# Main loop by a table of tiles: local pairs over 64 steps, a ring of twelve slots, splits from the banks

## The chip, the core and the metric

The kernel runs on one core of a Trainium2 chip. The metric is the device time of one execution in microseconds (us). The core has TensorE (PE, matmuls, which write into eight PSUM banks), VectorE (DVE), ScalarE (ACT), GpSimd (POOL), and SyncE (SP), whose queue issues all DMAs here. Each engine works through its own instructions in order, and engines wait for one another by semaphores.

## What is computed

For 32 sequences of 512 tokens x 256 features (fp32), an attention layer with LoRA, a layer norm, and then a block that has local attention, a router that picks tokens, and heavy attention over the picked ones.

```python
Q, K, V = (x @ W.T + b + 2 * (x @ A.T @ B.T) for q, k, v)      # 16 heads of 16
attn = softmax(Q K^T / 4); out = lora_linear(attn V, Wo, ...)   # + x, layer norm -> x1
local_attn(ln(x1)): 8 heads of 64, windows of 64 tokens, each sees its own and both neighbours
route(x1): 50 iterations, top_k -> 128 query tokens, 256 key tokens
heavy_attn(rms(chosen)): 8 heads of 64;  result scattered back, added, layer norm
```

## The kernel before

The kernel has three parts that follow one another: the main loop, the router, and the heavy attention. The change touches only the main loop, `run(phases)`, and buffers that it uses.

The main loop has one **phase** per sequence and is a software pipeline over sequences. A full phase does five pieces of work for five different sequences at once: `load` (queries and keys of sequence p+2), `next` (first scores of p+1, for the softmax maximum), `cur` (second scores, exponentials and values of p), `prev` (output projection, norm, local attention of p-1) and `tail` (end of the local attention of p-2). A phase has 64 **steps** (m, k) = 16 x 4, numbered 4m + k here. Python loops over the same steps write each engine's instruction list, so an engine's order is fixed by the step at which a piece of work is written, and within a step by the code.

At each even step there is one unit u = step/2 of the large attention (32 per phase). PE makes two matmuls of the second scores into banks 2 and 3 (L875) and two of the first scores into banks 0 and 1 (L888). ACT takes the exponential of banks 2 and 3 (L536, 1024 columns). DVE takes the row maximum of banks 0 and 1 (L634, 1024 columns). PE's next second scores wait for ACT's exponential, and its next first scores wait for DVE's maximum. At every fourth step (k = 1) PE makes the values of the unit pair before (L742), and after each four of those ACT copies the result out (L527, `heads_out`).

All other PE work is in **tiles**. A tile is a group of PE instructions that fills one of banks 5, 6 and 7 in rotation, and is then taken out by ACT or DVE (table `TAKEN_BY`). A tile waits until the tile three places before it in the rotation has been taken:

```python
def bank(f, name):
    return PS[:, 5 + at[f, name] % 3, :]
...
if place >= 3:
    pe.wait_ge(*at_place(place - 3))
```

The tiles are: `tok` (transpose of attention output, L758; DVE divides, L659/L660), `aT` (L762), `y` (output projection, L767; DVE adds x, L670), `qk` (queries and keys, L773; ACT to `qk32`, L563), `v` (L778), `rt` (router scores, L783), `xl` (transposed norm output, L787; ACT L571 and then L574, DVE L702), `lp` 0 to 11 (local queries, keys, values; L196 to L198), `S` 0 to 15 (local scores, two tiles are written together; DVE maximum L642 to L645, ACT exponentials L552), `T` 0 to 15 (transposed local probabilities, L839; even ones taken by ACT L585, odd ones by DVE L686), `O` 0 to 3 (local values, L850; ACT L587), `lz` (local output projection, L858; DVE L689), and `mx` (transposed maxima, L753; DVE L625/L626 to `shift`). `T` and `O` of a head pair need the local probabilities divided by their sums: DVE takes reciprocals (L696), POOL multiplies (L510/L513).

`tiles_of(m, k, has)` gives the tiles of a step by rules. Local attention sits in steps 26 to 61 in a period of eight steps per pair of heads: at 0 and 4 an `S` pair, at 1, 3, 5 and 6 the `T` of the pair of heads before, at 7 its `O`. The layer norm of `prev` is at DVE steps 8 (statistics, L707/L710), 10 (L716) and 11, where DVE also does eight reductions for the router one after the other (L723).

Queries and keys are kept as a high part and a low part. POOL makes both from `qk32` (`split`, L476 and L479) into `parts`, SP writes these to DRAM (L397) and reads them back in stacked form (`stack`, L381, 12 DMAs per group of four heads) into `qs` and `ks`, of which there are two sets of eight slots.

## Time and profile before

| | |
|---|---|
| median of 3 runs | 5180.9 us (5175.0 to 5187.3) |
| profiled execution, own time | 5163.9 us |
| its span | 5162.2 us |
| main loop, first to last `x` added to the bias on POOL (32 times) | 230.6 to 3993.3 us |
| PE, DVE, ACT, POOL busy in the span | 85%, 59%, 50%, 25% |

A busy time of PE is the union of matmuls whose ends are modelled. An idle gap in the rows is shown in brackets with the engine and line that ended it.

### The profile page before, as it was taken

To read this page: it belongs to the slowest core of one execution; us is meant where nothing else is said; L and a number is where in the kernel's file an instruction comes from. 1 tells how busy PE (TensorE), PEld (TensorE's weight loads), DVE (VectorE), ACT (ScalarE), POOL (GpSimd) and SP (SyncE) were. 2 spreads that over 40 slices of the span, in tenths; PEclk is the share of its full clock that TensorE was granted. 3 is DMA by queue.
4 is the path that set the end of the run, shared out by engine and by line. 5 is a ranking of instruction groups with operands and counts; after the bars stand their busy time and mean duration, and the time that the engine had idled before them with its cause. 6 is when DMAs were issued, how large, how long until landed. Compare 5 with 4: busy or idle time off the path is not lost. (4 is left out here: it accounts for less than half of the span.)

```text
span 5162.2 us, 77232 instructions
## 1 busy us (share of the span) xinstructions
PE 4411.3 (85%) x27192; PEld 2722.3 (53%) x27192; DVE 3055.0 (59%) x6178; ACT 2560.2 (50%) x5404; POOL 1282.5 (25%) x1361
## 2 busy tenths in 40 slices
PE   3799999898989999999889999999988506999998
PEld 1355555455555555555455555555554305888887
DVE  4665666656665665656665656665563355666666
ACT  0455555555555555555555555555556332444443
POOL 1122222222222222222222222222212102444443
PEclk7899999999999999999999999999999758999998
DMA  3211111111211111211122111112100002222221
GB/s 110 82 60 63 58 58 58 63 64 61 64 59 58 59 59 63 67 58 58 62 67 66 59 63 58 58 59 65 60 26 17 14 0 64 72 72 72 72 72 58
DMA packets 192660, 307.37 MB, mean 60 GB/s; under 512 B 40416, under 2 KB 80288, under 8 KB 192288
## 3 DMA queue, kind: packets, MB, share of 16 engines
q1 hardware_dynamic: 192288, 302.48, 18.2%
q8 instruction: 225, 3.69, 0.3%
q14 instruction: 147, 1.20, 0.1%
HBM read 182.52 MB, written 117.70 MB: 58 GB/s over the span
## 5 line engine op out<-in xcount | busy, mean ns | idle before, releaser
L634 DVE TENSOR_REDUCE nmax<-PS 128x2 f32<-128x1024 f32 x1024 | 1252.9, 1224 | 836.9 <-PE PS L888 829.3
L536 ACT ACTIVATE probs<-PS 128x1024 f32<-128x1024 f32 x1024 | 1050.5, 1026 | 691.7 <-PE PS L875 686.5
L875 PE MATMUL PS<-qs,ks 50*128 50x512 f32 x2048 | 528.2, 512 | 158.4 <-ACT probs L536 157.6
L888 PE MATMUL PS<-ks,qs 48*128 48x512 f32 x2048 | 448.7, 433 | 189.7 <-DVE nmax L634 170.8
L510 POOL TENSOR_TENSOR pl_own<-pl_own,recl 128x768 f32<-128x768 f32 x192 | 281.6, 1467 | 1317.6 <-DVE recl L696 1317.6
L742 PE MATMUL PS<-probs,vx 128*17 128x512 f32 x4096 | 551.5, 611 | 0.0
L875 PEld LDWEIGHTS PS<-qs,ks 50*128 50x128 f32 x2048 | 195.7, 188 | 495.6 <-issue 256.7
L552 ACT ACTIVATE pl_own<-PS,nml 128x256 f32<-128x256 f32 (+1 forms) x768 | 333.6, 446 | 135.0 <-DVE nml L645 69.5
L888 PEld LDWEIGHTS PS<-ks,qs 48*128 48x128 f32 x2048 | 206.7, 198 | 228.9 <-DVE nmax L634 201.6
L839 PE MATMUL PS<-ident,pl_own 128*128 128x128 f32 x1344 | 245.0, 302 | 50.2 <-ACT xn L552 28.9
L1229 ACT ACTIVATE ph<-PS,nmh 128x257 f32<-128x257 f32 x256 | 118.3, 475 | 313.8 <-DVE nmh L1260 313.8
L839 PEld LDWEIGHTS PS<-ident,pl_own 128*128 128x128 f32 x1344 | 149.1, 148 | 222.2 <-ACT xn L552 112.2
L850 PEld LDWEIGHTS PS<-qk,vl 128*64 128x64 f32 x2560 | 188.9, 141 | 143.2 <-ACT qk L585 74.7
L196 PE MATMUL PS<-xlT,wl 128*128 128x512 f32 x512 | 223.9, 437 | 18.4 <-DVE xlT L702 18.4
L850 PE MATMUL PS<-qk,vl 128*64 128x256 f32 (+3 forms) x2560 | 230.7, 327 | 10.0 <-DVE qk L686 3.6
L858 PE MATMUL PS<-wlo,qkl 128*128 128x256 f32 x1024 | 234.6, 382 | 0.8 <-ACT qkl L587 0.8
L510 POOL TENSOR_TENSOR xn<-xn,recl 128x768 f32<-128x768 f32 x64 | 93.8, 1466 | 568.8 <-DVE recl L696 568.8
L485 POOL TENSOR_TENSOR xn<-xn,b_o 128x1024 f32<-128x1024 f32 x32 | 75.6, 2364 | 628.7 <-DMA xn<-in_x_dram 628.7
L817 PE MATMUL PS<-qkl 64*128 64x256 f32 x1536 | 214.5, 383 | 0.0
L858 PEld LDWEIGHTS PS<-wlo,qkl 128*128 128x128 f32 x1024 | 189.5, 190 | 35.0 <-DVE x L689 10.9
L577 ACT ACTIVATE qkl<-PS 128x512 f32<-128x512 f32 x128 | 76.5, 598 | 256.2 <-PE PS L198 256.1
L198 PE MATMUL PS<-xlT,wl 128*128 128x512 f32 x512 | 202.1, 395 | 0.0
(231 smaller groups left out, 9029.7 us busy)
## 6 DMA issues: line engine op xcount, KB each, us to landing
parts_d<-parts SPq DMA_DIRECT2D x256, 256.0 KB, 2.0
qs<-parts_d SPq DMA_DIRECT2D x768, 64.0 KB, 2.2
ks<-parts_d SPq DMA_DIRECT2D x768, 64.0 KB, 2.2
xT_s<-in_xT_dram SPq DMA_DIRECT2D x32, 512.0 KB, 3.6
xn<-in_x_dram SPq DMA_DIRECT2D x32, 512.0 KB, 3.6
norm_d<-xn SPq DMA_DIRECT2D x32, 512.0 KB, 2.6
light_d<-x SPq DMA_DIRECT2D x32, 512.0 KB, 2.9
norm<-norm_d SPq DMA_DIRECT2D x32, 512.0 KB, 4.8
```

Of the source, the lines that this page charges most:

```text
L196: nc.tensor.matmul(out_, a(LO), b(HI), start=start, stop=False)
L510: nc.gpsimd.tensor_tensor(wide, wide, recl[:, h, 0:3].rearrange("p (j a) -> p j a", a=1) .broadcast_to([P, 3, 2 * P]), ALU.mult).then_inc( ...
L536: nc.scalar.activation(probs[:, 2 * (n % 3):2 * (n % 3) + 2, :], PS[:, 2:4, :], ACT.Exp).then_inc(s_p, 1)
L552: ins = nc.scalar.activation(to[:, 2 * P * j:2 * P * j + wide], b[:, 2 * P * (j % 2):2 * P * (j % 2) + wide], ACT.Exp, bias=nml[:, h, j:j ...
L634: nc.vector.reduce_max(top[:, u // 2 % 4, u % 2, :], PS[:, 0:2, :], AX.X, negate=True).then_inc(s_max, 1)
L742: ins = nc.tensor.matmul(PS[32 * r:32 * r + W1, PV_BANK, :], vx[par][:, t, 4 * hg + r, :], probs[:, 2 * ((32 * curs + 2 * m + r // 2) % 3) ...
L817: ins = nc.tensor.matmul(into[r][:, at_], q[r][:, j * P - WIN:j * P + WIN], k[r][:, (j - 1) * P:(j + 1) * P], start=False, stop=True, skip ...
L839: ins = nc.tensor.transpose(b[:, at_ * P:(at_ + 1) * P], piece, ident[:, :])
L850: ins = nc.tensor.matmul(b[D2 * r:D2 * r + D2, first:last], vl[:, kb, D2 * (2 * n + r):D2 * (2 * n + r + 1)], pTl[:, from_:from_ + last - ...
L858: ins = nc.tensor.matmul(b[:, E * (t % 2):E * (t % 2) + E], alT[:, m, t * P:(t + 1) * P], wlo[:, m, :], start=m == 0, stop=m == M2 - 1)
L875: ins = nc.tensor.matmul(PS[:, 2 + a, :], ks[par][rows, slot, t * P:(t + 1) * P], qs[par][rows, slot, :], start=True, stop=True)
L888: ins = nc.tensor.matmul(PS[:, a, :], qs[1 - par][rows, slot, t * P:(t + 1) * P], ks[1 - par][rows, slot, :], start=True, stop=True)
```

## The change

The rules of `tiles_of` are replaced by a table `ORDER` from steps to tiles. The pairs of heads of the local attention are spread: their `S` pairs now stand at steps 26, 30, 38, 42, 50, 54, 58 and 62, and the last head pair's `T 12` to `T 15` and `O 3` go to steps 2 to 7 of the next phase (piece `tail`). `lz` becomes four tiles of one token block each (before two of two), at steps 11 to 15. `qk` goes from steps 4, 7, 9, 10 to 17, 19, 28, 32; `v` from 11 and 16 to 44 and 56; `xl` from 14 and 15 to 18. On DVE the statistics go to step 10, the normalization to 13, and the eight reductions for the router are spread one to a step over 16 to 23.

The splits no longer pass through `qk32` and POOL. ACT writes the high part from the bank, then DVE writes the low part from the same bank. `qs` and `ks` become one set of twelve slots, used as a ring (`ring`), so `stack` of a group is issued when the group that held its slots is done. `y`, `z` and `x1` become a double buffer `x1s`; the local probabilities `pls`, their transposes `pTl` and the local output `alT` get buffers of their own.

```diff
-    "qk": lambda name: BY_ACT,
+    "qk": lambda name: BY_DVE,
+ORDER = {
+    "tail": {2: ("T 12",), 3: ("T 13",), 4: ("T 14",), 5: ("T 15",), 7: ("O 3",),
+             11: ("lz 0",), 13: ("lz 1",), 14: ("lz 2",), 15: ("lz 3",)},
...
 def tiles_of(m, k, has):
+    return [name for piece in ORDER if piece in has for name in ORDER[piece].get(4 * m + k, ())]
+def ring(batch, group):
+    return 2 * ((G1 * batch + group) % 6)
...
+                    nc.vector.tensor_scalar(w_q[:, :, :], w_q[:, :, :], D1 ** -0.5, None, ALU.mult).then_inc(s_ready, 1)
...
-            qk32 = sb1("qk32", [P, 2 * C, S])
-            qs = [sb1(f"qs{n}", [P, H1 // 2, S], F32R) for n in range(2)]
-            ks = [sb1(f"ks{n}", [P, H1 // 2, S], F32R) for n in range(2)]
+            pTl = sb1("pTl", [P, 4 * HALF])
+            qs = sb1("qs", [P, 12, S], F32R); ks = sb1("ks", [P, 12, S], F32R)
...
-            pl_own = sb1("pl_own", [P, 3, 2 * HALF])
+            pls = sb1("pls", [P, 4, 2 * HALF]); alT = sb1("alT", [P, M2, S])
...
 # SyncE, order in a phase
+ stack(p + 1, 1); x; stack(p + 1, 2) after 8 units; write_parts(0); light_d; write_parts(1); shifts(0);
+ route_d; write_parts(2); norm_d; stack(p + 1, 3) after 16 units; write_parts(3); shifts(1);
+ stack(p + 2, 0) after 24 units; shifts(2); xT; shifts(3)
...
 # GpSimd
-                                link(nc.gpsimd.tensor_copy(parts[:, 0, :], q))
-                                link(nc.gpsimd.tensor_tensor(parts[:, 1, :], q, parts[:, 0, :], ALU.subtract))
+                            if "tail" in has:
+                                divide(prevs - 1, (6, 7))
...
+                                divide(prevs, range(6))
 # ScalarE
+                                        if kind == "qk":
+                                            act.wait_ge(c_full, full(f, name))
+                                            if 4 * loads + n:
+                                                act.wait_ge(s_parts[0], 16 * (4 * loads + n))
...
+                                            nc.scalar.activation(parts[:, 0, :], b, ACT.Identity,
+                                                                 bias=(b_q, b_k)[n // C][:, n % C:n % C + 1]).then_inc(s_qhi, 1)
 # VectorE
+                                        elif kind == "qk":
+                                            dve.wait_ge(s_qhi, 4 * loads + n + 1)
...
+                                            ins = nc.vector.scalar_tensor_tensor(
+                                                out=parts[:, 1, :], in0=b, scalar=(b_q, b_k)[n // C][:, n % C:n % C + 1],
+                                                in1=parts[:, 0, :], op0=ALU.add, op1=ALU.subtract)
...
-                                    if "prev" in has and 4 * m + k in (32, 40, 48, 56):
+                                    if ("prev" in has and 4 * m + k in (33, 45, 57)) or ("tail" in has and 4 * m + k == 1):
+                                        n = {33: 0, 45: 1, 57: 2, 1: 3}[4 * m + k]
...
-                                    if "prev" in has and (m, k) == (2, 3):
+                                    if "prev" in has and 16 <= 4 * m + k < 16 + 2 * T:
+                                        r, t = divmod(4 * m + k - 16, T)
```

How the order changes at three places. **The start of a phase on PE**, from the first scores on (L875/L888 before, L861/L873 after; `tok` is L758 before and L743 after; `lz` is L858 before; `T` is L825 after, L727 are values). Before:

```order
L875 MATMUL PS<-qs,ks 128x512 x2
L888 MATMUL PS<-ks,qs 128x512 x2
L758 MATMUL PS<-ident,oT 128x128 x4
L858 MATMUL PS<-wlo,qkl 128x256 x8
L758 MATMUL PS<-ident,oT 128x128 x4
L875 MATMUL PS<-qs,ks 128x512 x2
L888 MATMUL PS<-ks,qs 128x512 x2
```

And now:

```order
L861 MATMUL PS<-qs,ks 128x512 x2
L873 MATMUL PS<-ks,qs 128x512 x2
L743 MATMUL PS<-ident,oT 128x128 x4
L861 MATMUL PS<-qs,ks 128x512 x2
L873 MATMUL PS<-ks,qs 128x512 x2
L825 MATMUL PS<-ident,pls 128x128 x4
L743 MATMUL PS<-ident,oT 128x128 x4
L825 MATMUL PS<-ident,pls 128x128 x3
```

The projection `lz` has left the first two units, and the transposes `T 12` and `T 13` stand behind the second unit's scores.

**The router's reductions on DVE** (L723 before, L709 after; L673 and L670 take `v` and `y`; after, L659 takes `qk`, L608/L609 `mx`, L689 is the low part of `xl`, and L634 or L617 is the maximum of a unit). Before:

```order
L634 TENSOR_REDUCE nmax<-PS 128x2
L716 TENSOR_SCALAR x<-x,mv,sc 128x256 x4
L673 TENSOR_TENSOR vx<-PS,b_v 128x32x16
L723 ISA qkl,rs<-x,rt 128x256
L723 ISA rs 128x1
L723 ISA qkl,rs<-x,rt 128x256
L723 ISA rs 128x1
```

Now, steps 17 to 20:

```order
L659 SCALAR_TENSOR_TENSOR parts<-PS,b_q,parts 128x512
L608 CAST shift<-PS 16x128
L609 TENSOR_TENSOR shift<-PS,shift 16x128
L709 ISA qkl,rs<-x1s,rt 128x256
L709 ISA rs 128x1
L617 TENSOR_REDUCE nmax<-PS 128x2
L709 ISA qkl,rs<-x1s,rt 128x256
L709 ISA rs 128x1
L659 SCALAR_TENSOR_TENSOR parts<-PS,b_q,parts 128x512
L709 ISA qkl,rs<-x1s,rt 128x256
L709 ISA rs 128x1
L617 TENSOR_REDUCE nmax<-PS 128x2
```

The eight reductions no longer stand together ahead of one maximum; one stands at each step, with the low parts of `qk` and the `mx` copies between them.

**The same steps on PE**, steps 16 to 21 (L758 is `qk`, L738 `mx`, L772 `xl`, L727 values):

```order
L727 MATMUL PS<-probs,vx 17x512 x4
L758 MATMUL PS<-xT_s,w_q 128x512 x2
L738 MATMUL PS<-ident,nmax 16x128
L861 MATMUL PS<-qs,ks 128x512 x2
L873 MATMUL PS<-ks,qs 128x512 x2
L772 MATMUL PS<-ident,xn 128x128 x8
L758 MATMUL PS<-xT_s,w_q 128x512 x2
L861 MATMUL PS<-qs,ks 128x512 x2
L873 MATMUL PS<-ks,qs 128x512 x2
L727 MATMUL PS<-probs,vx 17x512 x4
L861 MATMUL PS<-qs,ks 128x512 x2
L873 MATMUL PS<-ks,qs 128x512 x2
```

Two units stand almost alone on PE between the second `qk` and the first `lp`, where before (steps 12 to 15) there were the values, two units and `xl`.

## Rows read from the trace of the kernel before

**Rows 1.** The page, section 1: busy time, share of span, instructions

```profile
PE 4411.3 (85%) x27192; PEld 2722.3 (53%) x27192; DVE 3055.0 (59%) x6178; ACT 2560.2 (50%) x5404; POOL 1282.5 (25%) x1361
```

**Rows 2.** Bias add of `x`, one per phase: min/median/max ns, first to last start

```profile
L485 POOL TENSOR_TENSOR xn<-xn,b_o x32: 2354/2362/2383, 230.6 to 3993.3; 128x1024 f32<-128x1024 f32 x32
```

**Rows 3.** Busy by stretch: 1000 us of the loop, then one phase up to step 57

```profile
core 0: us, PE busy (x) PEld busy (x) DVE busy (x) ACT busy (x) POOL busy (x), PEclk, DMA share, GB/s
1000.00:2000.00 1000.00, 908.01 (x5508) 508.95 (x5508) 599.63 (x1019) 544.71 (x1113) 232.87 (x264) 0.95 0.19 61
...
1439.69:1470.50 30.81, 30.67 (x152) 18.23 (x148) 16.89 (x34) 11.23 (x15) 7.39 (x10) 1.00 0.20 61
1470.50:1486.20 15.70, 10.70 (x43) 6.35 (x39) 9.31 (x20) 6.04 (x10) 7.43 (x7) 0.67 0.47 168
1486.20:1514.81 28.61, 28.61 (x157) 16.09 (x156) 16.80 (x23) 17.06 (x36) 0.20 (x1) 1.00 0.05 20
1514.81:1555.88 41.07, 35.15 (x272) 18.11 (x272) 25.64 (x43) 27.55 (x70) 13.47 (x15) 0.92 0.21 59
```

**Rows 4.** Timeline, steps 12 to 15: start, length, engine, line, [idle before]

```profile
1470.67 1.52 DVE L723 CUSTOM_DVE_ANT_0 qkl<-x,rt 128x256 f32<-128x256 f32 x1
1472.12 0.41 DVE L723 CUSTOM_DVE_ANT_0 qkl<-x,rt 128x256 f32<-128x256 f32 x1
...
1474.25 1.21 DVE L634 TENSOR_REDUCE nmax<-PS 128x2 f32<-128x1024 f32 x1
...
1475.52 0.80 PE L888 MATMUL PS<-ks,qs 48*128 48x512 f32 x2 [4.52 <-DVE nmax L634]
```

**Rows 5.** Timeline, steps 33 to 41: reciprocal to transpose, and an `S` pair

```profile
1514.34 0.19 DVE L696 RECIPROCAL recl<-suml 128x8 f32<-128x8 f32 x1
...
1514.61 1.47 POOL L510 TENSOR_TENSOR pl_own<-pl_own,recl 128x768 f32<-128x768 f32 x1 [32.28 <-DVE recl L696]
1514.81 0.50 PE L875 MATMUL PS<-qs,ks 50*128 50x512 f32 x2
...
1516.58 0.66 PE L839 MATMUL PS<-ident,pl_own 128*128 128x128 f32 x4
...
1517.61 0.47 ACT L552 ACTIVATE xn<-PS,nml 128x256 f32<-128x256 f32 x1 [0.75 <-DVE nml L645]
...
1518.41 2.69 SPq L381 DMA_DIRECT2D qs<-parts_d  x6
...
1519.90 1.04 ACT L536 ACTIVATE probs<-PS 128x1024 f32<-128x1024 f32 x1
...
1521.00 0.50 PE L875 MATMUL PS<-qs,ks 50*128 50x512 f32 x2 [1.63 <-ACT probs L536]
...
1524.54 0.55 PE L839 MATMUL PS<-ident,pl_own 128*128 128x128 f32 x3 [0.61 <-ACT xn L552]
```

**Rows 6.** Timeline, start of a phase

```profile
1439.69 0.50 PE L875 MATMUL PS<-qs,ks 50*128 50x512 f32 x2
1439.82 0.60 ACT L527 ACTIVATE oT<-PS 128x512 f32<-128x512 f32 x1 [0.62 <-PE PS L742]
...
1441.89 0.42 DVE L660 TENSOR_TENSOR qkl<-PS,rec 128x256 f32<-128x256 f32 x1
```

**Rows 7.** Timeline, other places: `qk` to its copy, `xl` to its low part

```profile
1455.52 1.88 PE L773 MATMUL PS<-xT_s,w_q 128*128 128x512 f32 x4
...
1457.44 0.69 ACT L563 ACTIVATE qk<-PS,b_q 128x512 f32<-128x512 f32 x1 [0.97 <-PE PS L773]
...
1477.40 0.78 ACT L571 ACTIVATE oT<-PS,lnb,lnw 128x512 f32<-128x512 f32 x1 [4.48 <-PE PS L787]
1478.21 0.63 ACT L574 ACTIVATE xlT<-oT 128x512 fp32r<-128x512 f32 x1
...
1478.88 0.69 DVE L702 TENSOR_TENSOR xlT<-oT,xlT 128x512 fp32r<-128x512 f32 x1 [1.29 <-ACT xlT L574]
```

**Rows 8.** The page, section 6: DMA issues, KB each, median us from issue to landing

```profile
qs<-parts_d SPq DMA_DIRECT2D x768, 64.0 KB, 2.2
...
xn<-in_x_dram SPq DMA_DIRECT2D x32, 512.0 KB, 3.6
```

More of the change, by code:

```diff
@@ L408, in _ @@
                                 sp.dma_start(x_s[:, :, :], seq(x, p - 1).rearrange("a (t p) e -> p (a t) e", p=P)).then_inc(s_x, 16)
+                            if "next" in has:
+                                if "cur" in has:
+                                    sp.wait_ge(s_s2, 32 * curs + 8)
+                                stack(p + 1, 2)
+                            if "load" in has:
+                                write_parts(0)
                             if "tail" in has:
-                                sp.wait_ge(*taken(f, "lz 1"))
+                                sp.wait_ge(*taken(f, "lz 3"))
@@ new lines, in _ @@
+                            if "next" in has:
+                                if "cur" in has:
+                                    sp.wait_ge(s_s2, 32 * curs + 16)
+                                stack(p + 1, 3)
+                            if "load" in has:
+                                write_parts(3)
+                            if "next" in has:
+                                shifts(1)
+                            if "load" in has:
+                                if "cur" in has:
+                                    sp.wait_ge(s_s2, 32 * curs + 24)
+                                for m in range(2):
+                                    sp.wait_ge(s_parts[m], 64 * (loads + 1))
+                                stack(p + 2, 0)
@@ L416, in _ @@
+                            if "next" in has:
+                                shifts(2)
                             if "xT" in has:
@@ L581, in _ @@
                                         elif kind == "T":
-                                            if n == 0 and "load" in has:
-                                                act.wait_ge(s_split, 8 * (loads + 1))
                                             at_ = 2 * HALF * (n % 4 // 2)
@@ L682, in _ @@
                                         elif kind == "T":
-                                            if n == 1 and "load" in has:
-                                                dve.wait_ge(s_split, 8 * (loads + 1))
                                             at_ = 2 * HALF * (n % 4 // 2) + 4 * P
```

242 lines of the change are left out of this document (91 added, 151 removed), and 9 rows, old and new, of the table ORDER.

## The prediction

> **What bounds the kernel now.** I read the busy shares of the page first, then the busy time by stretches of one phase, then the timeline where PE stands idle. PE is busy 85% of the span, the other engines 25 to 59% [rows 1], so the first question is what PE waits for in the main loop. The bias add of `x`, which occurs once per phase, runs from 230.6 to 3993.3 us in 32 calls [rows 2], which is 3762.7/31 = 121.4 us per phase with the thin phases at both ends. The phase in [rows 3] takes 124.4, from 1439.69 to 1564.10. For a full phase I take 122.8 on average, my estimate between the two; there are 29 full ones.
>
> In 1000 us of the loop PE is busy 908 [rows 3]: 92 us idle in 8.14 phases, or 11.3 us per phase. In the phase shown the idle time has two places. Steps 14 to 17 take 15.70 with 10.70 busy, so 5.0 idle, and the stretch of the local attention (steps 34 to 57) takes 41.07 with 35.15 busy, so 5.9 idle. The rest runs without gaps (30.67 busy of 30.81, 28.61 of 28.61): there PE itself is the bound, and a tile that is moved there costs its own PE time, as it did where it came from.
>
> The first place: DVE does the eight router reductions in one row ahead of a unit's maximum. That maximum starts at 1474.25, and PE's first scores have waited 4.52 for it [rows 4]. The second place: an `S` pair costs DVE and ACT a long chain. From the unit's second scores (1514.81) ACT's first local exponential is 2.80 away (1517.61), and the next large exponential starts only at 1519.90, so that the second scores after it start at 1521.00, with 1.63 idle before them [rows 5]. Two units thus take 6.19 with far less PE work in them.
>
> A third cost does not show as idle: the clock. The granted clock is 0.67 in the stretch with the 5.0 idle, 0.92 in the local attention, 1.00 elsewhere, and 0.95 over the loop [rows 3]. So about 10% of the time, 12 us per phase, runs at 1.2 instead of 2.4 GHz, always behind or among the waits. Only part is paid, since half of it covers idle or waiting time: I put the cost at 3 to 4 us per phase. PE's own work at full clock is then 122.8 - 11.3 - 4 = 107.5 us per phase. The change leaves this work as it is (the same matmuls, `lz` cut in four), so it can win at most 15 us per phase and 29 x 15 = 440 us in all. What it wins is decided by the waits that stay or are new.
>
> **The change part by part.**
> *Splits off POOL.* POOL is 25% busy and nobody's bound [rows 1], so its eight instructions per phase are worth nothing by themselves. ACT's copy stays at 0.69 [rows 7], and DVE gets four more operations of the size of other copies from a bank, 0.69 each: 2.8 us more on an engine that is busy 60% of the loop. Where no DVE wait ends last this is free; in steps 17 and 19 it is not (below). One gain is real. A router reduction takes 0.41 alone, but in the stretch from 1470.67 two of them took 1.52 while POOL was splitting [rows 4]. The Trainium skill, page "SBUF — State Buffer", section "Who interferes with whom", says that a DVE instruction with two SBUF inputs contends with a GpSimd instruction that reads SBUF; the trace fits it. In the new steps 16 to 23 POOL is idle, so I take 0.35 + 0.08 = 0.43 for each of the eight.
> *Ring, double buffers, SP's new order.* `stack` of 12 DMAs and its landing must end ahead of the group's first use. Its issue now comes one group (8 units, some 28 us) ahead, against 2 x 2.7 us of issuing (6 DMAs took 2.69) and 2.2 of landing [rows 5, 8]. The x load stands behind `shifts(3)` and `stack(p+1, 1)`, is issued near 13 us into the phase and lands 3.6 later [rows 8], POOL adds the bias in 2.4 [rows 2], and `y 0` is due at 22. Nothing here ends last; if `x` were late the cost would be some microseconds at step 9.
> *Phase start (new wait, steps 0 to 7).* The last heads' reciprocal is now at step 1, behind the unit's maximum and `tok 0` on DVE. Count from the phase's first second scores. Now `tok`'s DVE work ends 2.62 later (1442.31 - 1439.69) [rows 6], and it will again. From the start of a reciprocal to the transpose it releases are 1516.58 - 1514.34 = 2.24, two POOL multiplications [rows 5]. So `T 12` starts at 4.9. PE reaches it at 2.4 (the unit 1 scores follow the exponential and the maximum of unit 0 by 2.1 to 2.4). It stands 2.4 us, with everything behind it in the queue. With 0.6 for unit 1's own wait (nothing is left between units 0 and 1 but one transpose, where `lz` was before) and 0.4 for `O 3` and `y 0`, which wait for copies of `T 15` and `aT 1`, this is 3.4. At the phase's end `mx 3` waits for the bank of `S 14`: 0.4 more.
> *Steps 16 to 23 (the old wait in a new form).* PE has little here: after `qk 1` come two units alone. DVE's list from `mx 0` to the low part of `xl 1` is long, and each `qk` makes it wait for ACT. Count from unit 8's second scores. `qk 0` starts at 1.7; from its start to ACT's copy are 1.92, the copy takes 0.69 [rows 7]; so DVE takes it at 4.3 to 5.0, `mx 0` until 5.7, a reduction until 6.15, the maximum of unit 9 until 7.4. ACT meanwhile has `exp 9`, a `heads_out` of 0.6 and the two `xl` of 0.78 + 0.63 each [rows 6, 7], then `qk 1` until 9.4. DVE: low part of `qk 1` until 10.15, reduction 10.6, maximum 10 until 11.8, low part of `xl 0` (0.69), reduction, low part of `xl 1` until 13.7. `lp 0` waits for the last of these. PE gets from unit 8 to unit 12 in 16.9, and its own work there is 13.5: a wait of 3.4, in three pieces of 0.8, 1.05 and 1.55.
> *The local attention.* ACT's exponentials of an `S` pair start 2.80 after the unit's scores and take 1.81, so the pair's first bank is free at 3.7. The tile three places after it now follows at once: `T 2` (step 39), `lp 3` (51) and `T 9` (59) are reached at 2.3 to 2.4, so each waits 1.3 to 1.5. `O 0` (41) waits 0.65 for `T 3`, as an odd or even `T` did before (0.61 [rows 5]). Sum 5.0. The five other `S` places have an `lp` or `v` behind them and cost nothing.
> *The sum.* New waits: 3.4 + 0.4 + 3.4 + 5.0 = 12.2 per phase. Idle before: 11.3. Of the difference of 0.9 I take off 0.2, since the modelled tails of the matmuls hide some of the before's waits. 29 x 0.7 = +20 us. The clock: the waits are two clusters of over 3 us within some 4 us and three short ones, where before they were one of 4.5 and six short ones. I take the same clock loss. So the profiled 5163.9 becomes 5184. The runs' median of 5180.9 is 17 above the profiled one, which gives 5201, so 5200 us. For this forecast's own range, 1 us per phase either way in the waits and in the clock gives 5165 to 5240.
>
> **The rivals.**
> *The clock stays up (faster).* Before, the clock falls behind the unbroken 4.52 idle [rows 3, 4]. The longest unbroken gap I expect now is 2.4. If such gaps do not bring it down, 3.5 to 4 us per phase come back: 5200 - 29 x 3.8 = 5090. For it: gaps are shorter. Against it: the local attention had 0.92 with gaps of only 1.63 and 0.61, so short gaps can do it in company. The Trainium skill, page "TensorE: Matmul & The Clock Gate", section "HAM oscillation — how this bites in real kernels", ties each fall of the clock to an idle gap of PE inside a loop; by that rule the two clusters would have to stay short enough. Chance 0.24.
> *The spread works (much faster).* If DVE and ACT keep up better than my lists say, only half of the 12.2 and half of the clock loss stay: -8 per phase, 5200 - 232 = 4970. For it: DVE is 60% and ACT 54% busy in the loop [rows 3]. Against it: the waits are chains through two engines, not totals. Chance 0.13.
> *The clock falls twice on dense work (slower).* Both clusters are followed by work that PE alone bounds (`tok`, `T`, `O` at steps 2 to 7, `lp` at 22 to 24), where before only one was. Behind the old wait the half clock cost 2.9 us: steps 14 to 17 took 15.7 with 5.0 idle, and hold some 7.8 of work [rows 3]. One such stretch more per phase, partly in idle time, is 2 us: 5200 + 29 x 2 = 5260. It decides if the gap of 2.4 at `T 12` alone brings the clock down. Chance 0.15.
> *It does not do what it says:* a `stack` or an SP wait comes late and PE waits for data at steps 16, 32 or 48. With 20 us of slack I give it 0.03, at 5300 or more.
>
> **How the numbers follow.** Forecast 0.45, rivals 0.24, 0.13, 0.15, 0.03. A measurement of this kernel tells about 0.2% (10 us) from no change. Of the forecast's 0.45, 0.05 lie below 5170 and 0.12 within 5171 to 5191. Faster: 0.24 + 0.13 + 0.05 = 0.42; same 0.12; slower 0.28 + 0.15 + 0.03 = 0.46. The range leaves out most of the second rival and the last: 5050 to 5270. Cases of both signs hold most of the chance, so the forecast's own range stands beside it: 5165 to 5240.
>
> **What would show it.** Right: a phase of about 123.5 us; PE idle ahead of the first `T` of a phase for 2 us or more, released by POOL; idle ahead of `lp 0` released by DVE's low part of `xl`; idle of 1.3 ahead of `T 2`, `lp 3`, `T 9` released by ACT's local exponentials; granted clock again near 0.95. Wrong: a phase under 121 us with these gaps absent or the clock near 1.00, or over 125 with new ones at the `stack` waits.

## The result, and the profile after

The changed kernel takes 5096.02 us (median of 4 runs, 5095.48 to 5101.57) against 5177.94 us for the kernel before in the same comparison: a ratio of 0.984, interval [0.982, 0.987]. It is 82 us faster. The forecast was 5200, "the same or slightly slower". The direction was wrong. The time lies inside the wide range of 5050 to 5270, which held cases of both signs, and outside the forecast's own range of 5165 to 5240.

The page of the changed kernel, header and section 1:

```profile
span 5093.8 us, 77140 instructions
...
PE 4382.4 (86%) x27192; PEld 2690.4 (53%) x27192; DVE 3091.9 (61%) x6369; ACT 2570.7 (50%) x5404; POOL 1026.2 (20%) x1105
```

Against [rows 1], POOL lost 256 instructions and 256 us, DVE gained 37 us, and PE, with the same 27192 matmuls, is busy 29 us less. The matmuls are the same, so I read the shrinking as time at the lower clock; the phases of one kernel under a2_spread_before bear this out.

The busy time by stretches of the changed kernel (columns as in [rows 3]). First 28 whole phases, then the 1000 us of [rows 3], then one phase, whole and in five parts (steps 0 to 5, 6 to 21, 22 and 23, 24 to 37, and 38 to the end), and last five phases in a row:

```profile
228.34:3584.34 3356.00, 3064.66 (x18892) 1702.09 (x18890) 2094.77 (x3689) 1884.36 (x3834) 585.46 (x696) 0.98 0.19 63
...
1000.00:2000.00 1000.00, 914.08 (x5671) 507.95 (x5674) 626.02 (x1098) 565.22 (x1155) 175.32 (x208) 0.99 0.20 64
...
1423.33:1542.80 119.47, 109.16 (x682) 60.80 (x678) 74.91 (x132) 67.33 (x138) 21.02 (x25) 0.99 0.19 63
...
1423.33:1434.38 11.05, 8.49 (x56) 5.65 (x52) 6.63 (x13) 4.70 (x7) 3.61 (x4) 0.85 0.39 115
1434.38:1463.78 29.40, 28.65 (x158) 16.29 (x157) 18.00 (x37) 15.59 (x22) 6.58 (x9) 1.00 0.20 68
1463.78:1469.73 5.95, 3.90 (x17) 2.55 (x18) 5.08 (x14) 1.62 (x2) 0.00 (x0) 1.00 0.23 84
1469.73:1494.46 24.73, 24.73 (x135) 12.23 (x134) 14.82 (x21) 16.20 (x35) 3.61 (x4) 1.00 0.29 97
1494.46:1542.80 48.34, 43.38 (x322) 24.07 (x321) 30.38 (x48) 29.22 (x72) 7.22 (x8) 1.00 0.09 28
...
2498.53:2617.96 119.43, 109.13 (x681) 60.79 (x677) 74.90 (x132) 67.33 (x138) 21.01 (x25) 0.99 0.19 63
2617.96:2739.59 121.63, 110.77 (x681) 61.83 (x677) 74.86 (x132) 67.34 (x138) 21.01 (x25) 0.97 0.19 62
2739.59:2862.07 122.48, 112.19 (x681) 62.42 (x677) 74.96 (x132) 67.55 (x138) 21.02 (x25) 0.96 0.19 61
2862.07:2983.15 121.08, 110.78 (x681) 61.49 (x677) 75.02 (x132) 67.45 (x138) 21.01 (x25) 0.97 0.19 62
2983.15:3102.65 119.50, 109.15 (x681) 60.84 (x677) 74.89 (x132) 67.33 (x138) 21.01 (x25) 0.99 0.19 63
```

The same 28 phases of the kernel before:

```profile
219.19:3651.76 3432.57, 3110.74 (x18928) 1742.01 (x18924) 2067.02 (x3526) 1877.51 (x3837) 815.44 (x924) 0.95 0.19 61
```

Divided by 28, this is the accounting on which the rest of the text stands:

| per phase, us | before | after |
|---|---|---|
| length | 122.59 | 119.86 |
| PE idle | 11.49 | 10.41 |
| PE busy | 111.10 | 109.45 |
| time at the 1.2 GHz level | 11.5 | 4.8 |

The last row is summed from the records of the granted clock; the rounded means 0.95 and 0.98 give 12.3 and 4.8 (twice the missing share, times the length). So 2.73 us per phase went, 1.08 of them idle time and 1.65 busy time at the lower clock. Times 28 that is 76.6 us. The thin phases at the start take 9.1 back (the first whole phase begins at 228.34, not 219.19) and the end gives 1.0: 68.4, the difference of the two spans. The profiled execution of before (5163.9) was 14.0 below the median of this comparison and that of the changed kernel 0.5 below its own, which makes up the rest to 82.

The five consecutive phases in the fence show the clock at work with nothing else changed. The instruction counts are all but the same and idle time is 10.3 to 10.9, yet the phases last 119.4 to 122.5, and the busy time follows the clock: 109.1 at 0.99, 110.8 at 0.97, 112.2 at 0.96. By the records of the granted clock none of the 28 phases of the changed kernel is free of the lower level: each has 3.4 us of it or more.

What PE waits for, 1000 to 3000 us (16 to 17 phases), in the changed kernel; the columns are the line that waits, what it waits for, total us, times and the longest:

```profile
PE PS L825 <- ACT pls L530: 42.6, 34, 1.4
PE PS L825 <- POOL pls L468: 37.8, 17, 2.2
PE PS L180 <- ACT pls L530: 23.9, 17, 1.4
PE PS L180 <- DVE xlT L689: 18.2, 16, 1.1
PE PS L873 <- DVE nmax L617: 15.2, 16, 1.5
PE PS L836 <- DVE pTl L674: 12.0, 17, 0.7
PE PS L861 <- ACT probs L516: 10.1, 33, 0.4
```

The 4.52 of [rows 4] is gone. In its place stands one wait of 2.2 for POOL at the start of a phase (`T 12`), and several of 0.4 to 1.5. The timeline of the changed kernel at the places the prediction named (start, length, engine, line, [idle before]):

```profile
1423.33 0.50 PE L861 MATMUL PS<-qs,ks 50*128 50x512 f32 x2
...
1425.88 0.19 DVE L683 RECIPROCAL recl<-suml 128x8 f32<-128x8 f32 x1
...
1427.58 0.40 POOL L468 TENSOR_TENSOR pls<-pls,recl 128x128 f32<-128x128 f32 x1
...
1428.12 1.09 PE L825 MATMUL PS<-ident,pls 128*128 128x128 f32 x4 [2.22 <-POOL pls L468]
...
1463.78 0.50 PE L861 MATMUL PS<-qs,ks 50*128 50x512 f32 x2 [0.41 <-ACT probs L516]
...
1465.19 0.50 PE L873 MATMUL PS<-ks,qs 48*128 48x512 f32 x2 [0.91 <-DVE nmax L617]
...
1466.83 0.47 PE L180 MATMUL PS<-xlT,wl 128*128 128x512 f32 x1 [1.14 <-DVE xlT L689]
...
1498.18 0.66 PE L825 MATMUL PS<-ident,pls 128*128 128x128 f32 x4 [1.40 <-ACT pls L530]
...
1501.69 1.74 PE L836 MATMUL PS<-pTl,vl 128*64 128x192 f32 x20 [0.73 <-DVE pTl L674]
...
1519.52 0.50 PE L180 MATMUL PS<-xlT,wl 128*128 128x512 f32 x1 [1.40 <-ACT pls L530]
...
1534.89 0.55 PE L825 MATMUL PS<-ident,pls 128*128 128x128 f32 x3 [1.11 <-ACT pls L530]
```

The larger waits that were forecast are there, behind the engines named: `T 12` behind POOL, `lp 0` behind DVE, `T 2`, `lp 3` and `T 9` behind ACT. The router reductions (min/median/max ns) are even now:

```profile
L709 DVE CUSTOM_DVE_ANT_0 qkl<-x1s,rt x256: 414/418/427, 252.1 to 3954.2; 128x256 f32<-128x256 f32 x128
```

### The profile page after: what moved, and what is told of

Read it like the earlier page. It is cut to its first block and busy times, and to the rows that moved or that the text cites. A ratio compares the mean times of both kernels' runs of the same rounds, so it can differ in the third digit from the quotient of the medians.

```text
span 5093.8 us, 77140 instructions
## 1 busy us (share of the span) xinstructions
PE 4382.4 (86%) x27192; PEld 2690.4 (53%) x27192; DVE 3091.9 (61%) x6369; ACT 2570.7 (50%) x5404; POOL 1026.2 (20%) x1105
## 5 line engine op out<-in xcount | busy, mean ns | idle before, releaser
L617 DVE TENSOR_REDUCE nmax<-PS 128x2 f32<-128x1024 f32 x1024 | 1251.8, 1222 | 648.7 <-PE PS L873 634.1
L465 POOL TENSOR_TENSOR pls<-pls,recl 128x768 f32<-128x768 f32 x256 | 375.8, 1468 | 2610.5 <-DVE recl L683 2610.5
L530 ACT ACTIVATE pls<-PS,nml 128x256 f32<-128x256 f32 (+1 forms) x1024 | 444.5, 446 | 249.0 <-DVE nml L626 124.1
L861 PE MATMUL PS<-qs,ks 50*128 50x512 f32 x2048 | 519.3, 503 | 37.3 <-ACT probs L516 37.1
L727 PE MATMUL PS<-probs,vx 128*17 128x512 f32 x4096 | 544.9, 604 | 0.1
L873 PE MATMUL PS<-ks,qs 48*128 48x512 f32 x2048 | 432.1, 417 | 85.9 <-DVE nmax L617 70.5
L825 PE MATMUL PS<-ident,pls 128*128 128x128 f32 x1792 | 328.7, 305 | 160.1 <-ACT pls L530 79.4
L861 PEld LDWEIGHTS PS<-qs,ks 50*128 50x128 f32 x2048 | 192.8, 185 | 431.0 <-issue 330.7
L825 PEld LDWEIGHTS PS<-ident,pls 128*128 128x128 f32 x1792 | 210.4, 151 | 360.2 <-issue 204.8
L180 PE MATMUL PS<-xlT,wl 128*128 128x512 f32 x512 | 228.1, 446 | 81.2 <-ACT pls L530 44.8
L873 PEld LDWEIGHTS PS<-ks,qs 48*128 48x128 f32 x2048 | 199.6, 191 | 126.2 <-DVE nmax L617 96.2
L836 PE MATMUL PS<-pTl,vl 128*64 128x256 f32 (+3 forms) x2560 | 225.9, 323 | 26.4 <-DVE pTl L674 24.2
L836 PEld LDWEIGHTS PS<-pTl,vl 128*64 128x64 f32 x2560 | 177.1, 138 | 132.2 <-DVE pTl L674 51.2
L843 PE MATMUL PS<-wlo,alT 128*128 128x256 f32 x1024 | 242.4, 385 | 0.8 <-ACT alT L570 0.8
L843 PEld LDWEIGHTS PS<-wlo,alT 128*128 128x128 f32 x1024 | 189.5, 190 | 60.7 <-DVE x1s L677 36.2
L181 PE MATMUL PS<-xlT,wl 128*128 128x512 f32 x512 | 207.9, 406 | 0.0
L530 ACT ACTIVATION_READ_ACCUMULATOR pls<-PS,nml 128x1 f32 x1024 | 207.8, 203 | 0.0
L182 PE MATMUL PS<-xlT,wl 128*128 128x512 f32 x512 | 207.5, 405 | 0.0
```

Source lines behind the costliest of these rows:

```text
L180: nc.tensor.matmul(out_, a(LO), b(HI), start=start, stop=False)
L181: nc.tensor.matmul(out_, a(HI), b(LO), start=False, stop=False)
L465: nc.gpsimd.tensor_tensor(wide, wide, recl[:, h, 0:3].rearrange("p (j a) -> p j a", a=1) .broadcast_to([P, 3, 2 * P]), ALU.mult).then_inc( ...
L530: ins = nc.scalar.activation(to[:, 2 * P * j:2 * P * j + wide], b[:, 2 * P * (j % 2):2 * P * (j % 2) + wide], ACT.Exp, bias=nml[:, h, j:j ...
L617: nc.vector.reduce_max(top[:, u // 2 % 4, u % 2, :], PS[:, 0:2, :], AX.X, negate=True).then_inc(s_max, 1)
L727: ins = nc.tensor.matmul(PS[32 * r:32 * r + W1, PV_BANK, :], vx[par][:, t, 4 * hg + r, :], probs[:, 2 * ((32 * curs + 2 * m + r // 2) % 3) ...
```

## The experiments

My theory after the result had three parts. The gain comes from spreading the router reductions; the splits and the ring bring nothing; and much of it is time at the lower clock, so it depends on how PE's idle time is spaced as well as on its sum. The rivals were that the splits' way off POOL brings it, and that only idle time counts. "Length", "busy", "idle" and "half clock" (time at the 1.2 GHz level) are per phase, in us, over the same 28 phases as above. They come from one profiled execution of each kernel. That of the kernel before was 7 to 14 us faster than its medians, so differences of up to 0.5 us per phase against it are not to be leaned on.

| kernel | median us | before, same job | ratio, interval | length | busy | idle | half clock |
|---|---|---|---|---|---|---|---|
| before | | | 1 | 122.59 | 111.10 | 11.49 | 11.5 |
| after | 5096.02 | 5177.94 | 0.984 [0.982, 0.987] | 119.86 | 109.45 | 10.41 | 4.8 |
| a2_spread_before | 5066.20 | 5171.27 | 0.980 [0.978, 0.983] | 119.22 | 108.92 | 10.30 | 3.8 |
| c1_banks_before | 5177.16 | 5172.05 | 1.0015 [1.0006, 1.0025] | 122.60 | 111.79 | 10.81 | 12.4 |
| a3_bunch_after | 5120.59 | 5171.27 | 0.990 [0.988, 0.992] | 120.83 | 110.41 | 10.42 | 6.9 |
| a1_fill_before | 5163.77 | 5171.27 | 0.998 [0.996, 1.000] | 122.29 | 113.78 | 8.51 | 6.0 |
| d2_fill_S_before | 5153.71 | 5170.96 | 0.997 [0.996, 0.998] | 122.04 | 117.31 | 4.73 | 1.4 |
| a4_fill_after | 5098.82 | 5171.27 | 0.986 [0.983, 0.988] | 120.19 | 112.00 | 8.19 | 5.3 |
| d1_fill2_after | 5047.38 | 5170.96 | 0.976 [0.974, 0.978] | 118.48 | 112.34 | 6.14 | 1.6 |
| b1_T12_late | 5044.10 | 5172.05 | 0.976 [0.974, 0.977] | 118.43 | 109.62 | 8.81 | 5.2 |
| b2_S_late | 5076.73 | 5172.05 | 0.982 [0.980, 0.984] | 119.19 | 110.72 | 8.47 | 6.8 |
| b3_v_early | 5078.32 | 5172.05 | 0.982 [0.980, 0.984] | 119.36 | 109.14 | 10.22 | 4.1 |
| b4_all | 4920.74 | 5170.96 | 0.952 [0.951, 0.954] | 114.23 | 107.54 | 6.69 | 0.4 |
| b5_all_late_reductions | 4912.38 | 5170.96 | 0.951 [0.949, 0.952] | 113.99 | 107.61 | 6.38 | 0.4 |

### Which part of the change brings the gain

**a2_spread_before**: the kernel before with its reductions one to a step, 11 to 18. All tiles and splits stay where they were; only the reductions' unused output is laid out anew, and each reduction counts on the semaphore that `rt` waits for.

```diff
-                                    if "prev" in has and (m, k) == (2, 3):
+                                    if "prev" in has and 11 <= 4 * m + k < 11 + 2 * T:
```

> The kernel before, with one part of the change alone: the eight router reductions on DVE one per step, over steps 11 to 18. Both theories: the wait of 4.52 ahead of unit 7's first scores shrinks to under 1.5 (DVE's list over units 5 to 8 sums to 13.5 us, PE's to 13.8). Theory W: 3 to 4 us per phase, -90 to -115, to about 5075. Theory C: the stretch at half clock behind it goes too, 5 to 6 us per phase, -145 to -175, to about 5020, with a granted clock of 0.98 in the loop.

Measured: 105 us faster than before, 2.0%, which is more than the whole change. PE's waits of this kernel, 1000 to 3000 us:

```profile
PE PS L873 <- ACT probs L536: 79.3, 51, 1.6
PE PS L196 <- DVE xlT L702: 36.6, 16, 2.6
```

The kernel before had 72.2 us here for the maximum, 16 waits of 4.5; in its place `xl` is waited for 16 times for 2.3 on average. Idle time falls by 1.19 per phase, busy time by 2.18, half-clock time from 11.5 to 3.8. So two thirds of the gain of this one edit are clock. Three phases of this kernel in a row show what the clock costs with all else the same:

```profile
1288.51:1408.83 120.32, 110.33 (x683) 61.03 (x679) 74.65 (x126) 67.07 (x137) 29.10 (x33) 0.97 0.19 63
1408.83:1526.90 118.07, 107.49 (x681) 60.08 (x677) 74.47 (x126) 67.10 (x137) 28.91 (x33) 1.00 0.19 64
1526.90:1646.36 119.46, 108.98 (x683) 61.13 (x679) 74.50 (x126) 67.01 (x137) 29.10 (x33) 0.99 0.19 63
```

They hold 6.8, 0 and 3.4 us of half clock. PE is busy 107.5 us without it, and 0.42 to 0.44 us longer for each us of it.

**c1_banks_before**: the kernel before with the splits taken straight from the banks (ACT the high part, DVE the low part, POOL none).

```diff
-                            for n in range(2 * C):
-                                split(n)
+                                            ins = nc.vector.scalar_tensor_tensor(
+                                                out=parts[:, 1, :], in0=b, scalar=(b_q, b_k)[n // C][:, n % C:n % C + 1],
+                                                in1=parts[:, 0, :], op0=ALU.add, op1=ALU.subtract)
```

> The kernel before, with one part of the change alone: the splits taken by ACT and DVE straight from the bank, none on POOL, all tiles at their old steps. DVE gets 4 x 0.69 more, of which the two at steps 9 and 10 stand ahead of the late maximum of unit 7, and loses the 1.9 us by which POOL's splits stretched the reductions. Reading A (the two cancel): within 10 us of before, half-clock time as before. Reading B (the port was the main cost): -0.5 us or more of wait per phase, -15 to -50. Reading C (DVE's list is the bound): the two copies and their wait for ACT add 1 us per phase, +30.

Measured: 0.15% slower. The reductions of this kernel:

```profile
L735 DVE CUSTOM_DVE_ANT_0 qkl<-x,rt x256: 407/418/426, 252.4 to 4029.6; 128x256 f32<-128x256 f32 x128
```

The slow ones (two in 1.52, [rows 4]) are gone, and PE's long wait falls from 4.5 to 4.0 on average (1000 to 3000 us). The Trainium skill, page "SBUF — State Buffer", section "Who interferes with whom", says that a DVE instruction with two SBUF inputs contends with a GpSimd instruction that reads SBUF. The rows agree: with the splits off POOL no reduction takes longer than 0.43. But by these profiles the idle time saved (0.68 per phase) comes back as busy time (0.69) at a slightly lower clock. This part of the change is worth nothing by itself. The first whole phase begins 8.4 us later than before (227.58 against 219.19).

**a3_bunch_after**: the changed kernel with all eight reductions at step 18.

```diff
-                                    if "prev" in has and 16 <= 4 * m + k < 16 + 2 * T:
+                                    if "prev" in has and 4 * m + k == 18:
```

> The changed kernel, with the eight reductions back in one row, at step 18. The list of DVE up to the low part of xl 1 grows by the three reductions that stood behind it, 1.3 us, and the maxima of units 9 and 10 come up to 2 us later. Theory W: +1.3 to +2 us per phase, +40 to +60, about 5145. Theory C: the idle is then one long gap and the clock falls behind it in each phase, while lp 0, lp 4 and lp 8 are due: +3 to +4.5 per phase, +90 to +130, about 5200, granted clock in the loop back near 0.95.

Measured: 1.0% faster than before instead of 1.6%, so a bunch costs some 25 us here. Its idle time is that of the changed kernel (10.42 against 10.41). All of the loss is busy time, 0.96 per phase, with half-clock time up from 4.8 to 6.9. A theory that counts idle time alone gives no difference. Yet this kernel, with its reductions in one row, is still 51 us faster than before: the bunch stands at another place, among other tiles, and no long wait comes of it. PE's wait for the maximum, 1000 to 3000 us, against 72.2 and 4.5 in the kernel before:

```profile
PE PS L873 <- DVE nmax L617: 21.4, 16, 1.7
```

By a2 the spread of the reductions is enough for more than the whole gain, and by c1 the splits bring nothing. By a3 only some 25 of the changed kernel's 82 us hang on the spread once the other moves are made. So my theory holds in part: what all the faster kernels share is that the wait of 4.5 is gone, and as I read it the changed kernel does away with it twice, by the place of the reductions and by their spread. How much of the other 51 us each single move brings was not tried. On top of the spread the rest of the change costs: the changed kernel is 30 us slower than a2. Its new waits (2.2 at `T 12`, 1.4 at `T 2` and `lp 3`) eat the idle time that other moves free. The differences of 0.11 idle and 0.53 busy per phase, times 28, are 18 us, and the longer start is 8 (228.34 against 220.70 in a2). The rest lies at the end.

### What the lower clock costs, and where it goes

These four kernels add matmuls whose results nobody reads. They only fill time in which PE waits.

**a1_fill_before**: 18 of them ahead of the 4.52 wait of the kernel before.

```diff
+                                        if u == 7 and "prev" in has:
+                                            pe.wait_ge(*at_place(at[f, "xl 0"] - 3))
+                                            for _ in range(18):
+                                                nc.tensor.matmul(bank(f, "xl 0"), wl[:, HI, 0, 0:P], wl[:, HI, 0, 0:S], start=True, stop=True)
```

> The kernel before, with 18 dummy matmuls (128x512, some 0.22 us each, 3.9 us in all, into the free bank of xl 0) put on PE ahead of unit 7's wait for DVE's maximum, where PE stands idle for 4.52 us. They add work and take no wait away. Theory C (the changed kernel won by the clock: stretches at 1.2 GHz behind the old wait cost 2 to 3 us per phase): PE stays busy, the granted clock in steps 14 to 17 rises from 0.67 to near 1, and the kernel gets faster by 1.5 to 3 us per phase, 45 to 85 us in all, to 5095 to 5135. Theory W (it won by shorter waits, the clock costs nothing that is not waiting time anyway): no change or up to 10 us slower.

**d2_fill_S_before**: the same, and 7 more ahead of the second scores of each of the units 19, 23 and 27, where the kernel before waits for ACT.

```diff
+                                        if "prev" in has and u in (19, 23, 27):
+                                            for _ in range(7):
```

> The kernel before with the 18 dummy matmuls of a1 and 7 more (1.5 us) ahead of the second scores of units 19, 23 and 27, where PE waits 1.5 to 1.6 us behind an S pair. a1 halved the half-clock time (11.6 to 6.1 us per phase) and won 7 us only. Theory C at 0.45: the remaining half-clock time goes too, up to 2 us per phase more, to about 5110. Rival (the chain over DVE and ACT covers the half clock in this kernel, so it is paid little): 5150 to 5175.

Measured: 7.5 us (0.2%) for a1 and 17 us (0.3%) for d2. In a1 the half-clock time halves. By units of the phase, before had 7.9 us of it at units 6 to 8 (the long wait), 0.7 at 19 and 20, and 2.8 at 27 and 28; a1 has 1.2, 1.6 and 3.0 there. It is mostly gone at the long wait, and grew a little where the other waits are. In d2 nearly all of it is gone (1.4), and the stretch behind the old wait runs at full clock:

```profile
1471.38:1484.51 13.13, 11.78 (x61) 7.63 (x57) 9.89 (x20) 6.05 (x11) 7.67 (x7) 1.00 0.38 142
```

Still it gains only 0.55 us per phase. Units 7 to 9, which lose most of their half-clock time, take 18.2 us instead of 18.9. I read this so that DVE's list bounds the stretch, and PE's slow matmuls mostly ran while it would have waited; no run shows this apart. Seven matmuls are also a little more than a gap there takes (units 18, 22 and 26 get 0.42 longer each), so part of the gain is paid back. Of the kernel before this says that a faster clock alone, with DVE's bunch left as it is, brings little.

**a4_fill_after**: 8 of them in the changed kernel ahead of `T 12`, where PE waits 2.22.

```diff
+                                    if n == 12:
+                                        for _ in range(8):
+                                            nc.tensor.matmul(b, wl[:, HI, 0, 0:P], wl[:, HI, 0, 0:S], start=True, stop=True)
```

> The changed kernel, with 8 dummy matmuls (some 1.8 us) on PE ahead of T 12's wait for POOL at the start of each phase, where PE is idle for 2.2 us. Theory C: the 3.4 us at half clock there (steps 2 to 5) go away, and 0.3 to 0.8 us per phase with them: -10 to -25 us, to about 5078. Theory W: 0 to +10.

**d1_fill2_after**: the same, and 4 more ahead of unit 11's first scores and 4 ahead of `lp 0`, the next two gaps of the phase.

```diff
+                                        if u == 11 and "prev" in has:
+                                            pe.wait_ge(*at_place(at[f, "lp 0"] - 3))
+                                            for _ in range(4):
...
+                                    if n == 0:
+                                        for _ in range(4):
```

> The changed kernel with dummy matmuls at both of its long waits: 8 ahead of T 12 as in a4_fill_after, where the half-clock stretch left the phase start (-1.3 us there) and came back behind the wait ahead of lp 0 (+1.3), and 8 more in that wait (4 ahead of unit 11's first scores, 4 ahead of lp 0). Theory C (half clock is paid with 0.45 us per us in dense work and follows the least busy stretch): the rest of it goes to the local attention or away; -15 to -35 us against the changed kernel. Theory W: 0 to +10.

Measured: a4 changes nothing (5098.82). d1 gains 49 us against the changed kernel (0.84% by the ratios), with 16 more matmuls per phase than it. Two stretches of a4, the phase start and steps 22 and 23:

```profile
1428.04:1437.80 9.76, 9.32 (x62) 5.72 (x58) 6.47 (x13) 4.70 (x7) 3.61 (x4) 1.00 0.26 79
...
1467.20:1474.75 7.55, 5.51 (x16) 3.55 (x17) 5.06 (x14) 1.62 (x2) 0.00 (x0) 0.77 0.18 66
```

The same two in d1:

```profile
1410.29:1420.07 9.78, 9.36 (x63) 5.72 (x59) 6.48 (x13) 4.70 (x7) 3.61 (x4) 1.00 0.32 88
...
1449.46:1455.36 5.90, 5.90 (x24) 3.89 (x25) 5.07 (x14) 1.62 (x2) 0.00 (x0) 1.00 0.23 84
```

In a4 the phase start is 1.3 us shorter than the 11.05 of the changed kernel, at 1.00 instead of 0.85. But steps 22 and 23, which ran in 5.95 at 1.00, now take 7.55 at 0.77: the fall of the clock went from the first weak stretch to the next, and took the gain along. Over the 28 phases the same holds: the changed kernel has 3.3 us of half clock per phase at units 1 and 2 and 1.2 at units 11 and 12, a4 has none and 4.0. With the next two gaps filled as well both stretches keep 1.00, only 9 of the 28 phases still have any half clock, and the gain stays. The Trainium skill, page "TensorE: Matmul & The Clock Gate", section "HAM oscillation — how this bites in real kernels", ties each fall of the clock to an idle gap of PE inside a loop. The runs agree that filling gaps keeps the clock up (0.77 to 1.00). They add that where it falls depends on the other gaps too.

### The waits that the table made

**b1_T12_late**: `T 12` to `T 15` two steps later, `tok` at steps 0 to 3 ahead of them, `O 3` at 9.

```diff
-    "tail": {2: ("T 12",), 3: ("T 13",), 4: ("T 14",), 5: ("T 15",), 7: ("O 3",),
+    "tail": {4: ("T 12",), 5: ("T 13",), 6: ("T 14",), 7: ("T 15",), 9: ("O 3",),
-    "prev": {0: ("tok 0",), 2: ("tok 1",), 3: ("tok 2",), 4: ("tok 3",), 7: ("aT 0",)
+    "prev": {0: ("tok 0",), 1: ("tok 1",), 2: ("tok 2",), 3: ("tok 3",), 7: ("aT 0",)
```

> The changed kernel, with T 12 to T 15 two steps later (steps 4 to 7), O 3 at 9 and tok 0 to 3 at steps 0 to 3. The prediction's reading of the phase start (PE waits 2.2 us for POOL, nothing else is late): the wait goes, -2.2 us per phase. If half-clock time costs 0.45 us per us, wherever it falls, and the one behind this wait now falls behind the wait ahead of lp 0 (as in a4_fill_after), nothing more comes: -65 us, about 5032. Rival (a wait of y 0 or O 3 takes its place): under -20.

**b2_S_late**: `T 2`, `lp 3` and `T 9` one step later, behind the next unit's scores, so that ACT has freed the bank.

```diff
-38: ("S 4", "S 5", "T 1"), 39: ("T 2",), 40: ("T 3",)
+38: ("S 4", "S 5", "T 1"), 40: ("T 2", "T 3")
-51: ("T 7", "lp 3"),
+51: ("T 7",), 52: ("lp 3",),
-59: ("T 8", "T 9"), 60: ("T 10",)
+59: ("T 8",), 60: ("T 9", "T 10")
```

> The changed kernel, with T 2, lp 3 and T 9, which wait 1.2 to 1.4 us for a bank behind an S pair, moved behind the scores of the next unit (steps 40, 52, 60). Reading of the prediction (bank rotation, 3 waits, 4 us per phase): the units' own chain of 6.2 per two units then is the limit, and 0.9 to 2.5 us per phase are won, -25 to -70, about 5050. Rival (the next unit's maximum and exponential, queued behind the local ones on DVE and ACT, were late anyway): within 10.

**b3_v_early**: `v 0` from step 44 to step 21, in among the waits of steps 16 to 23.

```diff
-33: ("mx 1",), 44: ("v 0",)
+21: ("v 0",), 33: ("mx 1",)
```

> The changed kernel, with v 0 (1.8 us of PE, 0.69 of DVE) moved from step 44 to step 21, where PE waits 2.7 us in all for the low part of xl 1. Reading of the prediction (DVE's list is the bound there, PE has room): -1.8 + 0.7 = -1.1 us per phase, -30, about 5065; the granted clock stays near 0.99, since PE is busy where it was idle. Rival (v 0 takes its own bank turn ahead of lp 0 and delays it): +10 to +30.

**b4_all**: the three together.

> The changed kernel with the three moves of b1, b2 and b3 at once. Measured alone they gave -52, -20 and -18 us. If the waits are independent: 5096 - 90 = 5006. If half-clock time moves from one wait to the next and each of the three paid partly by it: 5020 to 5040.

Measured against the changed kernel's 5096: 52, 19 and 18 us less, 89 in sum; all three together 175 less. By the ratios the sum is 1.35% and b4 3.2%. The table tells why. In idle time the three are additive: 1.60, 1.94 and 0.19 per phase make 3.73, and b4 has 3.72 less. In busy time they are not: +0.17, +1.27 and -0.31 alone, -1.91 together. Alone each leaves the half-clock time near the 4.8 it was (5.2, 4.1) or raises it (6.8); together it is 0.4, all of it in the first of the 28 phases. b2 is the clearest: it removes 1.94 idle per phase and gains 0.67. Its half-clock time at the phase start lies later, 3.4 us of it in unit 2, where the changed kernel has 0.2 (and 3.1 in unit 1, around the wait): on dense work. Of these four kernels only the one with the whole set keeps PE at 2.4 GHz through the loop. The 28 phases of b4, and three stretches of one of them (steps 0 to 9, 18 to 23, and 38 to the end):

```profile
223.20:3421.69 3198.49, 3011.02 (x18892) 1655.61 (x18890) 2078.89 (x3689) 1879.26 (x3834) 584.52 (x696) 1.00 0.20 66
...
1363.99:1379.27 15.28, 14.30 (x107) 8.68 (x104) 9.39 (x16) 8.32 (x12) 5.96 (x5) 1.00 0.29 89
...
1395.16:1408.01 12.85, 11.12 (x53) 6.16 (x52) 9.67 (x24) 7.79 (x11) 0.00 (x0) 1.00 0.33 125
...
1432.80:1478.22 45.42, 41.63 (x313) 22.71 (x312) 29.52 (x47) 29.07 (x72) 7.21 (x8) 1.00 0.10 30
```

**b5_all_late_reductions**: b4 with the reductions two to a step at 22 to 25, behind both `xl`; `rt`, which needs them, goes from 25 to 27.

```diff
-                                    if "prev" in has and 16 <= 4 * m + k < 16 + 2 * T:
+                                    if "prev" in has and 22 <= 4 * m + k < 22 + T:
```

> b4, with the eight router reductions two to a step at steps 22 to 25, so that none stands ahead of the low part of xl 1 on DVE (rt goes to step 27). If DVE's list is what lp 0 waits for, its 6 x 0.43 = 2.6 us come off that wait, as far as it lasts: -1.5 to -2.5 us per phase against b4, -45 to -70. Rival (ACT's list of qk 1 and xl is the bound there): within 15 us of b4.

Measured: 4912.38, 4.9% below before and 3.6% below the changed kernel. Against b4 it is 8 us, and the two intervals overlap, so I call them equal. It computes all that the kernel before computes and beats both kernels.

From these runs the price of the lower clock can be read. With b4's 107.54 as PE's work at full clock, the kernels without added matmuls carry (busy - 107.54) / half-clock time: 0.31 before (3.56 / 11.5), 0.34 in c1, 0.36 in a2, 0.39 in b3, 0.40 after (1.91 / 4.8), 0.40 in b1, 0.42 in a3, 0.47 in b2. That the 107.54 holds for the older layout too is borne out by a2's phases without half clock (107.5). The price nears one half where the half-clock time lies on dense work, and it is least in the two kernels in which it lies around a long wait.

## Why the prediction was wrong

Point by point, in its own order.

- **What bounds the kernel**: right. PE bounds it, and PE's own work at full clock was put at 107.5 us per phase; b4 measured 107.54. That it fits to a tenth is luck, as it came from a phase length and a clock cost that were both estimates. The clock's cost of 3 to 4 us per phase: 3.56. That at most 15 us per phase were to be won: b5 won 8.6.
- **Splits off POOL, worth nothing**: right per phase (c1, 122.60 against 122.59; +0.15% in all), and so was 0.43 for a reduction (0.42).
- **Ring, double buffers, SP's order, worth nothing**: from 1000 to 3000 us no wait of PE in the changed kernel names a transfer, so nothing speaks against it; it was not tried apart. What I left out are the thin phases at the start, 9 us. As c1 has 8.4 of them, they seem to come with the splits, but not surely: in b4, which has the same splits, the first whole phase begins at 223.20.
- **Phase start**: the right place and engine. `T 12` starts 4.79 after the phase's first scores (4.9 forecast) and waits 2.22 (2.4). The cluster's sum was too large: the stretch has 11.05 - 8.49 = 2.56 idle, where I had 3.4. Of the 0.6 put beside `T 12` came 0.19, of the 0.4 for `O 3` and `y 0` nothing.
- **Steps 16 to 23**: right in its three pieces and their engines, too large in size. The pieces are 0.41, 0.91 and 1.14 against 0.8, 1.05 and 1.55. The way from unit 8 to unit 12 took 15.90 with 13.18 busy, 2.7 idle, where I had 16.9 with 13.5 and 3.4. The low part of `xl 1` ended 12.9 after unit 8's scores, not 13.7. Half of that lies in DVE's list from the second `qk`'s low part on: I added full durations there and got 3.55, where it took 3.11 (1463.58 to 1466.69), as each instruction starts a little ahead of the recorded end of the one before:

```profile
1453.83:1469.73 15.90, 13.18 (x63) 6.00 (x63) 11.06 (x27) 8.82 (x12) 0.00 (x0) 1.00 0.35 126
...
1463.58 0.41 DVE L709 CUSTOM_DVE_ANT_0 qkl<-x1s,rt 128x256 f32<-128x256 f32 x1
...
1463.92 1.22 DVE L617 TENSOR_REDUCE nmax<-PS 128x2 f32<-128x1024 f32 x1
1465.06 0.68 DVE L689 TENSOR_TENSOR xlT<-oT,xlT 128x512 fp32r<-128x512 f32 x1
...
1466.00 0.69 DVE L689 TENSOR_TENSOR xlT<-oT,xlT 128x512 fp32r<-128x512 f32 x1
```

- **Local attention**: 5.0, and 0.4 for the phase's end, forecast; 48.34 - 43.38 = 4.96 idle measured for both. `T 2` and `lp 3` wait 1.40 each, `T 9` 1.11, `O 0` 0.73, close to what was forecast; `mx 3` waits 0.18 instead of 0.4.
- **The sum, its term for waits: the first step that failed.** I set 12.2 of new waits against 11.3 of old idle time: +0.7 per phase after 0.2 for tails. The new waits are 2.56 + 2.7 + 4.96 and 0.1 between these places, together 10.3. The 1.9 that is missing lies in the phase start (0.8), steps 16 to 23 (0.7) and the local attention with the phase's end (0.4): small waits put beside the large ones that did not come, and a list of DVE that I had too long. The modelled tails of the matmuls do not explain it, since the waits at `T 2`, `lp 3` and `O 0`, worked out in the same way, came in full. Over the 28 phases the term was 10.41 - 11.49 = -1.08, not +0.7.
- **The sum, "I take the same clock loss": the second step that failed.** The half-clock time fell from 11.5 to 4.8 us per phase and its cost from 3.56 to 1.91: -1.65, where I had 0. With idle time in pieces of 0.4 to 2.2 the clock was down for less than half as long as with 4.5 in one piece, and in the local attention, where the kernel before had 3.5 us of it, not at all. Why it is less is not shown; a3 and the changed kernel show at least that the sum of idle time does not decide it (6.9 against 4.8 us, at 10.4 idle in both). Both terms together, -2.73 instead of +0.7, are 3.43 x 28 = 96 us; with the 8 that the two ends take back this is 88, and the forecast for the profiled execution was 5184, measured 5095.5.
- **The rivals.** "The clock stays up" named 5090 and is the nearest, but that its number fits within 6 us is luck: it took 3.8 per phase from the clock and nothing from the waits, where 1.65 came from the clock and 1.08 from the waits. "The spread works" (4970) did not happen in this table, as its new waits prevent it; b4 shows what it needs. "The clock falls twice" was right that the gap at `T 12` alone brings it down (0.85 in that stretch), wrong in that the other one then stays at 1.00. With the gap at `T 12` filled (a4) it falls there instead.
- **What would show it**: three of the five signs came as written, the waits at `T 12`, at `lp 0`, and at `T 2`, `lp 3` and `T 9`, with their engines. The length (119.9 against 123.5) did not, and neither did the clock (0.98 against 0.95); both are on the list of what would show the forecast wrong.

What stays open: why the time at the lower clock is 3.4 us in most phases of the changed kernel and 6.8 or 10.2 in some (119.4 to 122.5 in the fence above), which moves of the table bring the 51 us that a3 keeps, and the cost of the ring by itself.

## What to carry to other kernels

Where PE is near its bound, count a change of order in two terms, idle time and time at the lower clock, both from the same view of before and after. When you add up another engine's list, go from start to start and not by durations. Break up the longest gap first: here splitting one run of eight reductions on another engine brought more than the whole rewrite around it. Then do not judge the repairs of the remaining gaps one at a time: alone each may only move the fall of the clock, and together they paid twice their sum.
